# A new order of loads, splits and products, and merged high/low columns in the output projections

**Trace summary.** One profiled execution on the slowest core, in us unless ns is written; L12 is line 12 of the kernel. 1 busy time (PEld: TensorE's weight loads), 2 busy tenths in 40 slices (PEclk: granted clock), 3 DMA queues, 4 the chain that ended last, 5 costly groups with the idle time before them and its releaser, 6 DMA issues.

```text
span 1608.4 us, 25420 instructions
## 1 busy us (share of the span) xinstructions
PE 1551.4 (96%) x8854; PEld 1348.6 (84%) x8854; DVE 1217.4 (76%) x2718; ACT 782.1 (49%) x1687; POOL 619.3 (39%) x433
## 2 busy tenths in 40 slices
PE   4699988999999999999999999999999999999999
PEld 2488877898898899889889889889888888888887
DVE  8679967788787878788775774665898788687785
ACT  3457546445634644553464652673455443344442
POOL 3457655353211212222011100134565455676672
PEclk9899999999999999999999999999999999999999
DMA  5247576659286287467369748346321122312111
GB/s 174 101 172 244 203 270 224 223 175 411 98 314 231 78 293 252 150 235 277 125 210 367 245 157 319 138 167 230 105 66 53 53 79 86 105 40 66 53 40 53
DMA packets 113408, 276.63 MB, mean 172 GB/s; under 512 B 11649, under 2 KB 36609, under 8 KB 111873
## 3 DMA queue, kind: packets, MB, share of 16 engines
q1 hardware_dynamic: 94416, 241.96, 41.9%
q10 hardware_dynamic: 18864, 33.04, 6.7%
HBM read 226.71 MB, written 48.25 MB: 171 GB/s over the span
## 4 chain that ended last, share of the span: by engine, by line
PE 90%; DVE 5%; issue 2%; POOL 1%; ACT 1%; DMA 1%; SPq 0%; ACTq 0%; DVEq 0%; POOLq 0%
PE psG L664 16%; PE psG L666 16%; PE psG L665 16%; PE psX L664 4%; PE psX L666 4%; PE psX L665 4%; PE psX L852 3%; PE psX L807 3%; PE psZ L833 3%; PE psZ L824 2%; PE psZ L666 2%; PE psY L666 2%; PE psY L665 2%; PE psZ L664 2%; PE psZ L665 2%
## 5 line engine op out<-in xcount | busy, mean ns | idle before, releaser
L2200 POOL TENSOR_TENSOR parts<-stage,parts 128x512 fp32r<-128x512 f32 x160 | 238.0, 1509 | 162.0 <-ACT parts L1695 159.7
L664 PE MATMUL psG<-yh,parts 128*128 128x512 f32 x646 | 264.0, 409 | 0.0
L666 PE MATMUL psG<-yh,parts 128*128 128x512 f32 x646 | 254.0, 393 | 0.0
L665 PE MATMUL psG<-yl,parts 128*128 128x512 f32 x646 | 252.7, 391 | 0.0
L2268 POOL TENSOR_TENSOR vs<-v,omb 128x512 f32<-128x512 f32 x64 | 91.7, 1455 | 376.6 <-PE psX L807 209.1
L666 PEld LDWEIGHTS psG<-yh,parts 128*128 128x128 f32 x646 | 121.6, 188 | 26.8
L664 PEld LDWEIGHTS psG<-yh,parts 128*128 128x128 f32 x646 | 122.1, 189 | 21.8 <-issue 0.7
L665 PEld LDWEIGHTS psG<-yl,parts 128*128 128x128 f32 x646 | 122.3, 189 | 21.5
L664 PE MATMUL psG<-ah,parts 128*128 128x256 f32 x448 | 127.3, 284 | 4.7 <-POOL parts L2200 4.6
L665 PE MATMUL psG<-al,parts 128*128 128x256 f32 x448 | 125.4, 280 | 0.0
L666 PE MATMUL psG<-ah,parts 128*128 128x256 f32 x448 | 125.1, 279 | 0.0
(11 more groups left out here) (279 smaller groups left out, 4261.8 us busy)
## 6 DMA issues: line engine op xcount, KB each, us to landing
parts<-high_o SPq DMA_DIRECT2D x52, 512.0 KB, 6.4
parts<-low_o SPq DMA_DIRECT2D x52, 512.0 KB, 7.6
parts<-high_v SPq DMA_DIRECT2D x36, 512.0 KB, 5.2
parts<-low_v SPq DMA_DIRECT2D x36, 512.0 KB, 6.6
stage<-in_w SPq DMA_DIRECT2D x64, 256.0 KB, 3.1
parts<-high_k SPq DMA_DIRECT2D x23, 512.0 KB, 6.0
parts<-low_k SPq DMA_DIRECT2D x23, 512.0 KB, 6.9
parts<-high_q SPq DMA_DIRECT2D x23, 512.0 KB, 5.1
```

Of the source, the lines that this page charges most:

```text
L664: e.matmul(out, lh, rh, start=first, stop=False, skip_group_check=check)
L665: e.matmul(out, lh, rl, start=False, stop=False, skip_group_check=check)
L666: return e.matmul(out, ll, rh, start=False, stop=last, skip_group_check=check)
L2200: e.tensor_tensor(lo, raw, hi, ALU.subtract).then_inc(p_wl, 1)
```

**Timings so far.**

| | us |
|---|---|
| median of 3 runs | 1611.73 (1611.4 to 1614.48) |
| profiled execution, its own time | 1610.23 |
| its span | 1608.4 |
| TensorE busy | 1551.4 (96%) |
| TensorE weight loads busy | 1348.6 (84%) |
| VectorE busy | 1217.4 (76%) |
| ScalarE busy | 782.1 (49%) |
| GpSimd busy | 619.3 (39%) |

**Task.**

```python
x = x + attn(bi_wkv(x, fside, fside, w, u, cond), Wq, Wk, Wv, Wo, betas)
x = x + ffn(bi_wkv(x, fside, fside, w2, u2, cond), W1, W2, W3)

# attn: 16 heads of 128, segments of 128 tokens, per segment
scores = qq @ kk.T / scale, causal softmax
att = beta * (sigma_q @ mem / (sigma_q @ z)) + (1 - beta) * softmax @ vv
delta = vv - sigma_k @ mem / (sigma_k @ z);  mem += sigma_k.T @ delta
out = att @ Wo
# ffn: hidden = fwht(silu(x W1) * (x W3)); out = hidden @ W2
```

**Change tried.** In the output projections 1 to 7 the columns of `ah` and `al` lie side by side in one tensor. One matmul of 512 columns puts high by high into the left half of a PSUM bank and high by low into the right half, and one of 256 columns adds low by high to the left half. VectorE then adds both halves to `xb`, one after the other, and the second waits for the first. Projection 0 keeps its three matmuls. Elsewhere the points change up to which loads, saves and splits go in turns 0, 3, 4 and 6; turn 6 runs its scan steps ahead of the split; turn 30 makes its next keys and queries earlier; turn 5 has more room for scan steps in its last slot.

```diff
 BURST_ROOM = (700, 900, 2200, 4500, 3600, 4800, 2900, 4400)
 LAST_SCAN_ROOM = (600, 500, 1300, 1900, 1400, 1300, 1400, 1800)
 FIRST_PAIR_ROOM = (0, 0, 0, 0, 900, 0, 1200, 1000)
-FIRST_ROOM = (0, 0, 0, 0, 900, 700, 900, 1000)
+FIRST_ROOM = (0, 0, 0, 0, 900, 700, 900, 1900)
 FIRST_BURST_ROOM = (700, 900, 2200, 4500, 2200, 600, 2900, 2600)
 
 
...
         EKVb = sb(begin, "EKVb", [P, T])
         begin.close()
         sb(one, "pad5", [P, 8])
-        ah = sb(one, "ah", [P, 16, 256], F32R)
-        al = sb(one, "al", [P, 16, 256], F32R)
+        heads = sb(one, "heads", [P, 2, 16, 256], F32R)
+        ah, al = heads[:, 0, :, :], heads[:, 1, :, :]
         sb(one, "pad6", [P, 24])
         qT = sb(one, "qT", [P, 2, T])
         kT = sb(one, "kT", [P, 2, T])
...
                     wait_split(w, at)
                     for r in range(8):
                         cols = slice(128 * r, 128 * r + 128)
-                        k = three((G if m < 7 else X)[dc % 2][:, 0:256], hi[:, cols], lo[:, cols], ah[:, 8 * half + r, :],
-                                  al[:, 8 * half + r, :], half == 0 and r == 0, half == 1 and r == 7)
+                        out = (G if m < 7 else X)[dc % 2]
+                        last_row = half == 1 and r == 7
+                        if m == 0:
+                            k = three(out[:, 0:256], hi[:, cols], lo[:, cols], ah[:, 8 * half + r, :],
+                                      al[:, 8 * half + r, :], half == 0 and r == 0, last_row)
+                            continue
+                        e.matmul(out[:, :], hi[:, cols], heads[:, :, 8 * half + r, :], start=half == 0 and r == 0,
+                                 stop=last_row, skip_group_check=True)
+                        k = e.matmul(out[:, 0:256], lo[:, cols], heads[:, 0, 8 * half + r, :], start=False,
+                                     stop=last_row, skip_group_check=True)
                     k.then_inc(pe_o, 1)
 
             def turn_k(n):
...
                 if n > 0:
                     turn_att(n - 1)
                 bare = n in (0, NN - 2)
-                if n == SWAPPED:
+                if n in (SWAPPED, NN - 2):
                     kq_part(nx, "k", 0, 0)
                     kq_part(nx, "k", 0, 1)
                 elif more and not bare:
...
                 elif not more:
                     w.wait_ge(a_qm, 2 * n + 2)
                     up(0, 0, "1", G[0])
-                if bare:
+                if n == 0:
                     kq_part(nx, "k", 0, 0)
                 update(n, 0)
                 behind(n, 1)
                 if more:
-                    if n == SWAPPED:
+                    if n in (SWAPPED, NN - 2):
                         kq_part(nx, "k", 1, 0)
                     elif not bare:
                         v_block(n, 1, 0)
...
                 elif more:
                     if not bare:
                         v_block(n, 1, 1)
-                    kq_part(nx, "k", 0, 1 if bare else 0)
+                    if n < NN - 2:
+                        kq_part(nx, "k", 0, 1 if bare else 0)
                 turn_p(n)
                 update(n, 1)
                 if burst:
                     wo(n // 4 - 1, 1)
                 elif bare:
-                    kq_part(nx, "k", 1, 0)
+                    kq_part(nx, "k", 1, 0 if n == 0 else 1)
                 elif n == SWAPPED:
                     v_block(n, 0, 1)
                 elif more:
...
                 elif more:
                     if not bare:
                         kq_part(nx, "k", 1, 0)
-                    kq_part(nx, "k", 1, 1)
+                    if n == NN - 2:
+                        kq_part(nx, "q", 0, 0)
+                    else:
+                        kq_part(nx, "k", 1, 1)
                 else:
                     w.wait_ge(v_f3, 1)
                     up(0, 1, "3", G[1])
...
                 if burst:
                     kq_part(nx, "k", 0, 0)
                     kq_part(nx, "k", 0, 1)
+                elif n == NN - 2:
+                    kq_part(nx, "q", 0, 1)
                 elif more:
                     kq_part(nx, "q", 0, 0)
                 recall(n, 3)
...
                         kq_part(nx, "q", j, 0)
                         kq_part(nx, "q", j, 1)
                 elif more:
-                    kq_part(nx, "q", 0, 1)
+                    if n < NN - 2:
+                        kq_part(nx, "q", 0, 1)
                     kq_part(nx, "q", 1, 0)
                     kq_part(nx, "q", 1, 1)
                 if n == 0:
...
                 b, half = m // 2, m % 2
                 w.wait_ge(pe_o, 8 * m + 2 * dc + 2)
                 w.wait_ge(d_xb[b], 16 if b == 0 else 64)
-                src = (G if m < 7 else X)[dc % 2][:, 0:256].rearrange("p (h s r) -> p h s r", h=8, s=4)
+                bank = (G if m < 7 else X)[dc % 2]
                 dst = xb[:, dc, :].rearrange("p (s h r) -> p h s r", s=4, h=16)[:, 8 * half:8 * half + 8]
-                e.tensor_tensor(dst, dst, src, ALU.add).then_inc(v_xb, 1)
+                for part in (0, 1) if m else (1,):
+                    cut = slice(256 * part, 256 * part + 256) if m else slice(0, 256)
+                    src = bank[:, cut].rearrange("p (h s r) -> p h s r", h=8, s=4)
+                    if m and part:
+                        w.wait_ge(v_xp, 4 * (m - 1) + dc + 1)
+                    e.tensor_tensor(dst, dst, src, ALU.add).then_inc(v_xb if part else v_xp, 1)
 
             def gate(u, j, kind, bank):
                 k = 2 * u + j
...
 
             def high_w2(i):
                 if i == 0:
-                    w.wait_ge(d_had, 16)
+                    w.wait_ge(d_id, 48)
                     e.activation(had[:, :], hadf[:, :], ACT.Copy).then_inc(a_had, 1)
                 w.wait_ge(v_lv, 8 * i + 8)
                 w.wait_ge(pe_h, 2 * i)
...
                     load_ombeta(nx)
                 behind(n, 0)
                 exp_s(n, 0)
-                split_hi(o + 2 if burst else end - 1 if more else end)
+                if n > 0:
+                    split_hi(o + 2 if burst else end + 1 if n == 3 else end - 1 if more else end)
                 exp_s(n, 1)
                 behind(n, 1)
-                if n == SWAPPED:
+                if n in (SWAPPED, NN - 2):
                     copy_kq(nx, "k", 0, G[0])
                     exp_kq(nx, "k", 0, G[0])
                 elif more and not bare:
...
                     exp_u(4)
                 if burst:
                     copy_v(n, 1)
-                split_hi(o + 3 if burst else end if more else end + 1)
+                if n == SWAPPED:
+                    behind(n, 3)
+                split_hi(o + 3 if burst else 3 if n == 0 else end if more else end + 1)
                 behind(n, 3)
                 if n == SWAPPED:
                     copy_kq(nx, "k", 1, G[1])
...
                 elif more:
                     if n == SWAPPED:
                         copy_v(n, 0)
-                    else:
+                    elif n < NN - 2:
                         copy_kq(nx, "k", 0, G[0])
                         exp_kq(nx, "k", 0, G[0])
-                    split_hi(end + 1)
+                    split_hi(4 if n == 0 else end + 2 if n == 3 else end + 1)
                 behind(n, 5)
                 if burst:
                     split_hi(end)
...
                         copy_kq(nx, "k", j, G[j])
                         exp_kq(nx, "k", j, G[j])
                 if more:
-                    split_hi(end + (1 if burst else 2))
+                    split_hi(5 if n == 0 else end + (3 if n == 3 else 1 if burst else 2))
                     copy_kq(nx, "q", 0, G[0])
                     exp_kq(nx, "q", 0, G[0])
-                    split_hi(end + (3 if burst else 2))
+                    if n not in (0, 4):
+                        split_hi(end + (4 if n == 3 else 3 if burst else 2))
                     copy_kq(nx, "q", 1, G[1])
                     if n == 0:
                         exp_kq(nx, "q", 1, G[1])
+                    if n == 4:
+                        split_hi(end + 3)
                 else:
                     high_h(0, 0)
                     high_h(0, 1)
...
                 if n >= LATE_V:
                     scale_v(n)
                 behind(n, 0)
-                split_w(o + 2 if burst else end - 1 if more else end)
+                if n > 0:
+                    split_w(o + 2 if burst else end + 1 if n == 3 else end - 1 if more else end)
                 behind(n, 1)
                 behind(n, 2)
                 if n == 0:
                     ekv(4)
                     euv(4)
-                split_w(o + 3 if burst else end if more else end + 1)
+                if n == SWAPPED:
+                    behind(n, 3)
+                split_w(o + 3 if burst else 3 if n == 0 else end if more else end + 1)
                 behind(n, 3)
                 if burst:
                     split_w(o + 5)
                 behind(n, 4)
```

(38 more changed lines are left out.)

**Predicted.** TensorE was taken to set the end almost everywhere, so only its pace in the output projections and its stalls in the first turns could move the time. Savings of 9 + 5 + 3 + 3 = 20 us gave 1591 us, range 1582 to 1603.

**After the run.** New time over old: 0.9848, so faster.

The changed kernel took 1587.23 us (1585.33 to 1590.03, 4 runs) against 1611.57 us, a ratio of 0.9848 with an interval of 0.9827 to 0.9868: 24.3 us less.

The account below looks back on a forecast made before the run.

Parts of the forecast that it names:

- merged matmul: Output projections: same columns stream at the same rate, 0.349 us per triple before and after; 0 to 1 us over 448 triples.
- turn 0, split between the softmax halves: Turn 0: TensorE's 10.6 us wait for ScalarE's value-tile split; later split and earlier load give back about 9 us.
- turn 4, weights of the first projection: First output projection: most of the 4.9 us wait for split weights; tiles loaded a turn earlier save about 3 us.
- turn 6, y's low part: Turn 6: 6.5 us wait while GpSimd made weight splits first; scan steps now precede them, saving about 5 us.
- granted clock: Around turn 6, clock 0.89 costs about 0.11 x 23 = 2.5 us; some 3 us back over all stalls.
- doubled additions on VectorE: Output projections: the added VectorE passes were expected to run beside the next chunk.
- the forecast's way to a slower kernel: Waits move to GpSimd's tiles in turns 1 to 4, seven bursts wait about 1.5 us each: about 1620 us; slower 0.08.

**Why the prediction was right, and where its terms were off.**

The forecast was 1591 us, 20 us saved from TensorE's waits in the first turns and nothing to speak of from the merged matmul; measured were 1587.2 us, inside its range of 1582 to 1603 us. That the total came so near is in part luck: turn 0 gave 2.9 us less than was forecast, and turn 5, which was not counted, gave 3.8. The main cause was named rightly: the gain comes from the new order of loads, splits and products, which takes away waits of TensorE. With the merged matmul alone the kernel took 1610.9 us against 1611.1 us (ratio 0.9997, 0.9982 to 1.0012), while turns 0, 4, 5 and 6 became 19.7 us shorter. In each of these turns TensorE had waited for another engine that stood in its own fixed program before a weight tile that had not landed, or at the split of a weight tile (the making of its high and low part) that was not urgent.

The terms, in us. The waits are the drops between TensorE's waits in the two traces; the clock is what turns 0, 5 and 6 shortened beyond the drop of their waits (6.4 - 6.1, 3.8 - 2.4, 4.5 - 4.0), an estimate.

| term | forecast | measured |
|---|---|---|
| turn 0, split between the softmax halves | 9 | 10.6 - (0.8 + 3.7) = 6.1 |
| turn 4, weights of the first projection | 3 | 4.9 - 0.2 = 4.7 |
| turn 5, copy behind a split | none | 2.4 |
| turn 6, y's low part | 5 | 6.5 - 2.5 = 4.0 |
| turn 9, new wait | none | -1.7 |
| granted clock | 3 | 2.2 |
| merged matmul | 0 to 1 | 1.9 |
| turn 30, new order | none | 1.1 |
| sum | 20 | 20.7 (span: 22.0) |

- **Turn 0, 9 us forecast, 6.1 measured.** The forecast said that the later split and the earlier load give nearly all of it back. ScalarE's program has another split ahead, and that one now waits. With the split points moved and the loads left as they were, the first wait fell from 10.6 to 0.8 us and one of 5.3 us came up further on; with the loads moved too, 3.7 us are left, where ScalarE stands before a key tile, ahead of the copies that TensorE's next matmul waits for:

```profile
83.23 0.63 ACT L1715 ACTIVATE parts<-stage 128x512 fp32r<-128x512 f32 x1 [5.00 <-DMA stage<-in_wk]
84.27 0.63 ACT L1715 ACTIVATE parts<-stage 128x512 fp32r<-128x512 f32 x1 [0.41 <-DMA stage<-in_wk]
84.81 0.58 ACT L1875 ACTIVATE qT<-psG 128x512 f32<-128x512 f32 x1
85.28 0.59 ACT L1893 ACTIVATE etmp<-psG 128x512 f32<-128x512 f32 x1
```

  (ScalarE's timeline in the changed kernel; the last of these copies is done at 85.87 us, and TensorE's next matmul starts at 86.02 us.)
- **Turn 4, 3 forecast, 4.7 measured.** The reason held. With the two tiles' head start of turn 3 taken back, the waits for low parts returned (0.5, 1.0 and 3.3 us), turn 4 went from 49.6 to 56.3 us, and the kernel took 1592.9 us. The forecast left a part of these waits standing, but all except 0.2 us went.
- **Turn 5, missed.** A wait of 2.4 us before the second half of the scores, which the profile gives to "issue", was not counted, and with it went a granted clock of 0.94. Both are gone. The place of the query copy, which the change moves as well, isn't the cause: with it moved back the turn took 26.1 us. The rows put the gain down to the key tile's load, issued 12.6 us ahead of the turn and not 3.7; the load alone wasn't tried. How much turn 5 gives also varies by the clock: with only the split points of turn 0 moved, which leaves turn 5 as it was, it took 27.8 us at a clock of 1.00 with a wait of 1.5 us, and not 30.3 us.
- **Turn 6, 5 forecast, 4.0 measured.** That y's low part waited behind GpSimd's splits was right: with nothing to bring y ahead of them the wait was 6.5 us and the turn 34.4 us. But the forecast gave it to the scan steps run ahead of the split, and that was only one of two sufficient edits: without it the wait stayed at 2.5 us, and without the larger room in turn 5 at 2.3 us.
- **The clock, 3 forecast, about 2.2 by the turns' lengths.** The forecast's reckoning, (1 - granted clock) times TensorE's busy time, would give 5.1 us over these three turns (3.7 - 1.4, 1.7 - 0, 2.8 - 1.7), more than the turns' lengths leave for it. It counts too much, since a part of the low clock falls into the wait itself, where it costs nothing: in turn 0 of the kernel before, the granted clock was 0.75 within the wait (68.60 to 79.19 us), 0.50 for 4.8 us behind it (79.19 to 83.95) and 1.00 from there to the turn's end, so about 2.4 us were lost and not 3.7.
- **The merged matmul, 0 to 1 forecast, 1.9 measured.** The forecast said that the same columns stream at the same rate, and its price for a head row, 0.349 us both before and after, rests on one short stretch. Nearly so: over all seven projections (158.8 us before, 156.9 after) a head row became 4.2 ns cheaper, about 1%, and the kernel's time with the merge alone doesn't tell this from nothing. The Trainium skill's page "TensorE: Matmul & The Clock Gate", section "Wait — 56ns, not 53.3ns?", gives each warm matmul a fixed 2.5 ns on top of its columns, by which 448 fewer matmuls would save an estimated 1.1 us. The measured drop is larger, 4.2 ns per head row and 1.9 us, and the pace as such differs too: 512 columns take 0.233 us here and not the page's 0.216.
- **Turn 30, missed.** The forecast has no term for the earlier keys and queries of turn 30. It took 25.07 us before and 24.00 us after, and a wait of 0.8 us for VectorE's update of the memory (`mem`) is gone. This edit wasn't tried alone.
- **The doubled additions on VectorE** didn't come to be a wait: no row of TensorE's waits names them, and where nothing else differs the turns with a projection became 0.3 us shorter, not 1.5 us longer as in the forecast's way to a slower kernel.

**What to carry to other kernels.**

When all engines run fixed programs, a load that comes late stops everything behind it in the engine that waits for it, so look at what that engine does next, and whether someone waits for it; moving the stuck instruction back brings the stop to the next one unless the load moves as well. Count every wait in the table, those given to "issue" too, and reckon with a slow-clock stretch behind a wait, which may come or not. Fewer and wider matmuls gain little where the columns that stream stay the same (448 matmuls fewer were worth 1.9 us here).

**What the runs showed of the hardware.**

- The same wait of TensorE cost different amounts. With a wait of 2.5 us in turn 6, one profile had the granted clock at 0.94 over the turn and took 30.44 us; with the scan steps' order undone it had 1.00 and took 28.85 us with the same wait. In the first the matmuls behind the wait start 0.43 us apart (1.2 GHz), in the second 0.23 us (2.4 GHz). Turn 4 shows it as well: with its waits of 4.9 to 5.1 us for split weights it took 54.6 us at a clock of 1.00 in the kernel before, and 56.3 us at 0.97 with the merged matmul alone. A gain of a microsecond or two that is read from one turn of one profile can thus be the clock's. TensorE's timeline in the changed kernel, then in the kernel with that order undone:

```profile
261.31 0.72 PE L664 MATMUL psG<-parts,yh 128*128 128x512 f32 x1 [2.49 <-POOL yl L2251]
...
262.25 0.63 PE L666 MATMUL psG<-parts,yl 128*128 128x512 f32 x1
262.68 0.63 PE L664 MATMUL psG<-parts,yh 128*128 128x512 f32 x1
```

```profile
261.55 0.47 PE L664 MATMUL psG<-parts,yh 128*128 128x512 f32 x1 [2.51 <-POOL yl L2249]
...
262.32 0.40 PE L664 MATMUL psG<-parts,yh 128*128 128x512 f32 x1
262.55 0.39 PE L665 MATMUL psG<-parts,yh 128*128 128x512 f32 x1
```

- Stage loads of 256 KB took longer in turn 0 of the changed kernel: the two of the key tile, issued between saves, landed after 6.0 us (median), the same two in turn 0 of the kernel before after 3.1 us. By the Trainium skill's page "DMA: Bandwidth & Descriptors", section "Issuing engines are not separate DMA queues", transfers run on the same 16 DMA engines and interleave whatever engine issued them. The traces don't part this from other reasons.
- Turn 9's new wait of 1.7 us goes with the larger room in turn 5: it stands, as 1.4 to 1.7 us, in the three profiles of kernels that have it (the changed kernel, the one without turn 3's head start and the one without turn 6's new order), and in neither of the two without it. How a shift of scan steps four turns earlier brings it about wasn't tried; the profile names no releaser. It cost the kernel nothing that the times show (1586.0 us without the room, 1587.2 us with it, ranges that overlap).
